# Paired fp32r score products and attention output divided in token layout, in a conditioned transformer block

**Profiler page.** One profiled execution on the slowest core, in us unless ns is written; L12 is line 12 of the kernel. 1 busy time (PEld: TensorE's weight loads), 2 busy tenths in 40 slices (PEclk: granted clock), 3 DMA queues, 4 the chain that ended last, 5 costly groups with the idle time before them and its releaser, 6 DMA issues.

```text
span 527.5 us, 7939 instructions
## 1 busy us (share of the span) xinstructions
PE 458.8 (87%) x2507; PEld 267.1 (51%) x2507; DVE 357.5 (68%) x592; ACT 240.2 (46%) x332; POOL 125.2 (24%) x129
## 2 busy tenths in 40 slices
PE   2876779999869989999779989999779989985796
PEld 1443112446737753446637753356647743345595
DVE  4997887664788786754878786745887786216623
ACT  1221117875143257874233267874233357860533
POOL 1545004244030004243031004333121022200300
PEclk9888559999979999999979999999989999998999
DMA  8975521012550023002550022012540030000001
GB/s 250 240 204 161 146 68 48 2 33 66 157 152 0 3 64 96 2 29 77 164 133 0 1 80 78 1 50 73 166 114 1 0 112 3 1 1 0 1 1 46
DMA packets 35756, 37.23 MB, mean 71 GB/s; under 512 B 4574, under 2 KB 33875, under 8 KB 35735
## 3 DMA queue, kind: packets, MB, share of 16 engines
q1 hardware_dynamic: 35735, 36.97, 25.0%
HBM read 27.26 MB, written 9.45 MB: 70 GB/s over the span
## 4 chain that ended last, share of the span: by engine, by line
PE 70%; DVE 16%; issue 5%; SPq 3%; ACT 2%; DMA 2%; POOL 1%; DVEq 0%; ACTq 0%
PE Cb L452 11%; PE B L651 10%; PE B L438 10%; PE A L408 9%; PE A L342 7%; DVE mx L926 3%; PE Db L630 3%; PE B L492 3%; PE Cb L630 3%; DVE mx L933 3%; PE Db L465 2%; DVE hMR L906 2%; DVE B L964 2%; DMA QS<-in_w_fc 2%; PE B L419 2%
## 5 line engine op out<-in xcount | busy, mean ns | idle before, releaser
L926 DVE TENSOR_REDUCE mx<-A 128x1 f32<-128x512 f32 x202 | 134.4, 688 | 43.3 <-PE A L408 43.3
L763 ACT ACTIVATE Pr<-B 128x1024 f32<-128x1024 f32 x128 | 127.2, 1019 | 60.2 <-PE B L438 59.5
L408 PE MATMUL A<-KS,QS 108*128 108x512 bf16 x202 | 79.7, 408 | 6.3 <-DVE mx L926 3.8
L438 PE MATMUL B<-QS,KS 111*128 111x512 bf16 x256 | 77.5, 388 | 2.9 <-DVE x L975 2.7
L452 PE MATMUL Cb<-Pr,V 128*32 128x512 f32 x512 | 68.2, 605 | 0.2 <-ACT Pr L763 0.2
L1170 POOL TENSOR_TENSOR mres<-mres,mr 16x128 f32<-16x128 f32 x16 | 6.7, 418 | 194.1 <-ACT mres L781 194.1
L408 PEld LDWEIGHTS A<-KS,QS 108*128 108x128 bf16 x202 | 19.8, 102 | 63.8 <-DVE mx L926 42.1
L651 PE MATMUL B<-W2H,oH 128*128 128x288 f32 x144 | 50.5, 351 | 0.0
L438 PEld LDWEIGHTS B<-QS,KS 111*128 111x128 bf16 x256 | 21.7, 102 | 47.5 <-ACT Pr L763 19.5
L651 PE MATMUL B<-W2L,oH 128*128 128x288 f32 x144 | 42.5, 295 | 0.0
L651 PE MATMUL B<-W2H,oL 128*128 128x288 f32 x144 | 42.3, 294 | 0.0
(11 more groups left out here) (166 smaller groups left out, 905.1 us busy)
## 6 DMA issues: line engine op xcount, KB each, us to landing
QS<-qk_scratch SPq DMA_DIRECT2D x96, 72.0 KB
KS<-qk_scratch SPq DMA_DIRECT2D x96, 72.0 KB
qk_scratch<-qk SPq DMA_DIRECT2D x16, 378.0 KB
xs<-in_x SPq DMA_DIRECT2D x4, 576.0 KB, 3.9
x<-in_x SPq DMA_DIRECT2D x4, 576.0 KB, 4.1
out<-x SPq DMA_DIRECT2D x8, 288.0 KB, 2.2
Pr<-in_w_ada SPq DMA_DIRECT2D x6, 216.0 KB, 5.1
QS<-in_w_fc SPq DMA_DIRECT2D x1, 1296.0 KB, 10.5
```

The source lines that it names most:

```text
L408: pe.matmul((A[n % 2] if bank is None else bank)[:, :], QS[0:QROWS, h, qb * P:(qb + 1) * P], KS[0:QROWS, h, :], start=True, stop=True).the ...
L438: i = pe.matmul(BB[u % 2][:, j, :], KS[0:MROW + 3, h, kb * P:(kb + 1) * P], QS[0:MROW + 3, h, :], start=True, stop=True)
L763: act.activation(Pr[:, u % 4, :, :], BB[u % 2][:, :, :], ACT.Exp, scale=SCALE).then_inc(ex, 1)
L926: dve.tensor_reduce(mx[:, g % 2, n:n + 1], (A[n % 2] if bank is None else bank)[:, :], AX, ALU.max, negate=True).then_inc(mxd, 1)
```

**Timings so far.**

| what | value |
|---|---|
| median of three runs | 527.93 us (526.86 to 531.01) |
| profiled execution | span 527.5 us; its own time is not listed apart from the runs |
| TensorE busy | 458.8 us, 87% |
| VectorE busy | 357.5 us, 68% |
| ScalarE busy | 240.2 us, 46% |
| GpSimd busy | 125.2 us, 24% |
| mean granted TensorE clock | 0.942 |
| chain that ended last | 70% TensorE, 16% VectorE |

**Task.**

```python
# B, L, C = 4, 512, 288; H = 16 heads of D = 18; FF = 1152; all float32
ada = silu(c) @ W_ada + b_ada
shift_msa, scale_msa, gate_msa, shift_mlp, scale_mlp, gate_mlp = split(ada, 6, axis=-1)
h = layernorm(x) * (1 + scale_msa) + shift_msa
qkv = (h @ W_qkv + b_qkv).reshape(b, l, 3, H, D)
scores = einsum('blhd,bmhd->bhlm', q * D ** -0.5, k)
o = einsum('bhlm,bmhd->blhd', softmax(scores), v).reshape(b, l, C)
x = x + gate_msa * (o @ W_proj + b_proj)
h = layernorm(x) * (1 + scale_mlp) + shift_mlp
x = x + gate_mlp * (gelu(h @ W_fc1 + b_fc1) @ W_fc2 + b_fc2)
```

**Change tried.** q and k are kept in two fp32r parts, and three pairs of parts are stacked on 54 rows. Even heads lie on partitions 0 to 63, odd heads on 64 to 127, and the two products of a pair of heads are issued one after the other on these row halves, into two banks. Row maxima are formed for two heads at once, in one pair of banks (`AA`, or `Cb` and `Db` together), by one reduction of 1,024 elements for each partition. The maxima are subtracted by two rows in place of three. The attention output is brought to token layout undivided, divided there into a dense tile `oN`, brought back in three chunks of channels and projected with 7 products of a token tile in place of 12. The third part of q and k, and the low part of the output on GpSimd, go.

```diff
-QROWS = 6 * D
+NPART = 2
+TERMS = ((0, 0), (0, 1), (1, 0))
+QROWS = len(TERMS) * D
 MROW = QROWS
+HALF = 64
+PG = N1 // 2
+NP = NG * PG
-        QS, KS = sb("QS", [P, H, L], bf16), sb("KS", [P, H, L], bf16)
+        QS, KS = sb("QS", [P, NPAIR, L], f32r), sb("KS", [P, NPAIR, L], f32r)
-        A = [ctx.enter_context(nc.psum_tensor(f"A{i}", [P, L], f32)) for i in range(2)]
+        AA = ctx.enter_context(nc.psum_tensor("A", [P, 2, L], f32))
+        A = [AA[:, i, :] for i in range(2)]
...
-        EARLY = 8
...
+        EARLY = 4
+        LATE = [(g, q) for g in (2, 3) for q in range(EARLY if g == 2 else 0, PG)]
+        SPREAD = LATE[2:]
+        LATE_AT = [LATE[:2]] + [SPREAD[len(SPREAD) * u // 14:len(SPREAD) * (u + 1) // 14] for u in range(14)] + [[]]
+        def late_bank(g, q):
+            return CDB if (g, q) == (2, EARLY + 1) else AA
...
-        def row_max(b, g, n, bank=None):
+        def pair_products(out, b, g, q):
+            h, qb = 2 * g + q // TT, q % TT
+            for par in range(2):
+                r = slice(HALF * par, HALF * par + QROWS)
+                i = nc.tensor.matmul(out[:, par, :], QS[r, h, qb * P:(qb + 1) * P], KS[r, h, :], start=True, stop=True)
+            i.then_inc(p1, 1)
+        def row_max(b, g, q, bank):
...
+            else:
+                pe.wait_ge(mxd, NP * b + PG * g + q)
+            pair_products(bank, b, g, q)
...
         def scores(b, g, u):
...
             for j in range(2):
-                h = g * G + 2 * hp + j
-                i = pe.matmul(BB[u % 2][:, j, :], KS[0:MROW + 3, h, kb * P:(kb + 1) * P], QS[0:MROW + 3, h, :],
+                r, h = slice(HALF * j, HALF * j + MROW + NPART), 2 * g + hp
+                i = pe.matmul(BB[u % 2][:, j, :], KS[r, h, kb * P:(kb + 1) * P], QS[r, h, :],
                               start=True, stop=True)
...
-        def sums(b, g):
-        def spread(b, g):
+        def to_tokens(b, g):
...
+            for qb in range(TT):
+                i = pe.transpose(Db[:, qb * P:(qb + 1) * P], oS[:, qb * P:(qb + 1) * P], ident[:, :])
+            i.then_inc(den, 1)
+        def to_channels(b, c, bank):
...
+            for qb in range(TT):
+                i = pe.transpose(bank[:, qb * P:(qb + 1) * P], oN[:, qb, c * P:(c + 1) * P], ident[:, :])
+            i.then_inc(ot, 1)
+        def project(b, t, c):
...
+            if c == KC:
+                return pe.matmul(o, o_rest[:, ts], WpR[:, :], start=False, stop=True)
+            for k, (x, w) in enumerate(((o_hi, WpH), (o_hi, WpL), (o_lo, WpH))):
+                i = pe.matmul(o, x[c][:, ts], w[:, c, :], start=(c == 0 and k == 0), stop=False)
...
+        def maximum(b, g, q, bank):
...
+            dve.tensor_reduce(mx[:, g % 2, :, q], bank[:, :, :], AX, ALU.max, negate=True).then_inc(mxd, 1)
...
         def normalize(b, g):
             dve, i = nc.vector, NG * b + g + 1
-            dve.wait_ge(rct, i)
-            dve.tensor_tensor(oS[:, :], oS[:, :], Db[:, :], ALU.mult).then_inc(om, 1)
+            o = Db[:, :].rearrange("p (q e) -> p q e", e=32)
+            dve.wait_ge(den, i)
+            dve.reciprocal(rec[:, :], o[:, :, D]).then_inc(rinv, 1)
+            dve.wait_ge(rinv, i)
+            dve.tensor_tensor(oN[:, :, g * G * D:(g + 1) * G * D].rearrange("p t (j d) -> p t j d", j=G),
+                              o[:, :, 0:D].rearrange("p (t j) d -> p t j d", j=G),
+                              rec[:, :].rearrange("p (t j) -> p t j", j=G).unsqueeze(3).to_broadcast([P, TT, G, D]),
+                              ALU.mult).then_inc(om, 1)
```

More of the change, by code:

```diff
@@ L43 @@
 PER = [len(range(i, QKT, QB)) for i in range(QB)]
-QROWS = 6 * D
+NPART = 2
+TERMS = ((0, 0), (0, 1), (1, 0))
+QROWS = len(TERMS) * D
 MROW = QROWS
+HALF = 64
+NPAIR = H // 2
+assert MROW + NPART <= HALF
 FM = FF // P
-BC = FM + QKT + NG
+NC = KC + 1
+BC = FM + QKT + NC
 U = 2 * TT
 N1 = G * TT
+PG = N1 // 2
+NP = NG * PG
+MROWS = 2 * NPART * 16
+STACK = 2 * len(TERMS) * 2 * 16
 def qk_rows(m):
@@ L187, in build @@
-        REST = [(g, n) for g in range(3) for n in range(EARLY if g == 2 else N1)][2:]
+        EARLY = 4
[4 more added lines that the diff above has]
+            return CDB if (g, q) == (2, EARLY + 1) else AA
+        REST = [(g, q) for g in range(3) for q in range(EARLY if g == 2 else PG)][1:]
@@ L188, in build @@
         MLP_P1 = [REST[len(REST) * m // FM:len(REST) * (m + 1) // FM] for m in range(FM)]
-        MLP_P1 = [u[-4:] + u[:-4] for u in MLP_P1]
+        MLP_P1 = [u[-2:] + u[:-2] for u in MLP_P1]
         ROWS_AT = 4
-        assert (0, N1 - 1) in sum(MLP_P1[:ROWS_AT], []) and (2, 0) in sum(MLP_P1[ROWS_AT + 1:], [])
+        assert (0, PG - 1) in sum(MLP_P1[:ROWS_AT], []) and (2, 0) in sum(MLP_P1[ROWS_AT + 1:], [])
         def load_gate(sp, b):
@@ L229, in front @@
                 sp.wait_ge(g_wp, 1)
-                sp.wait_ge(v_wp, 2)
+                sp.wait_ge(v_wp, 4)
                 sp.wait_ge(v_w2, 4)
-                sp.wait_ge(d_one, 16)
+                sp.wait_ge(v_one, 1)
+                ones(sp)
             if read[0] is not None:
@@ L238, in front @@
             parts_out(sp, b, 4)
+            if isinstance(b, int):
+                sp.wait_ge(d_one, 16 * 2)
             tiles_there(sp, count, 4)
@@ L243, in front, with ones, part @@
                 stacks(sp, g, read[g])
+        def ones(sp):
+            for r in (MROW, HALF + MROW):
+                sp.dma_start(KS[r:r + NPART, :, :].rearrange("p h (a t) -> p (h a) t", t=P).bitcast(f32),
+                             mr[0:NPART, 0, 0, :].bitcast(f32).unsqueeze(1).to_broadcast([NPART, NPAIR * L // P, P])).then_inc(d_one, 16)
         def stacks(sp, g, read):
             q0, k0 = g * G * D, (H + g * G) * D
-            def part(j, r0):
-                return scr[j, r0:r0 + G * D, :].rearrange("(h r) t -> r h t", r=D)
-            hs = slice(g * G, (g + 1) * G)
+            def part(j, r0, par):
+                return scr[j, r0:r0 + G * D, :].rearrange("(h s r) t -> s r h t", s=2, r=D)[par]
+            hs = slice(2 * g, 2 * g + 2)
             if read is not None:
                 sp.wait_ge(p2, read)
-            for i, (j, k) in enumerate(((0, 0), (0, 1), (0, 2), (1, 0), (1, 1), (2, 0))):
-                sp.dma_start(QS[i * D:(i + 1) * D, hs, :], part(j, q0)).then_inc(d_stk[g], 16)
-                sp.dma_start(KS[i * D:(i + 1) * D, hs, :], part(k, k0)).then_inc(d_stk[g], 16)
+            for i, (j, k) in enumerate(TERMS):
+                for par in range(2):
+                    rows = slice(HALF * par + i * D, HALF * par + (i + 1) * D)
+                    sp.dma_start(QS[rows, hs, :].bitcast(f32), part(j, q0, par)).then_inc(d_stk[g], 16)
+                    sp.dma_start(KS[rows, hs, :].bitcast(f32), part(k, k0, par)).then_inc(d_stk[g], 16)
         def body(sp, b, more):
@@ L388, in v_front @@
                   C, (hAR[:, ts], WqR[:, n])).then_inc(vv, 1)
-        def row_max(b, g, n, bank=None):
+        def pair_products(out, b, g, q):
+            h, qb = 2 * g + q // TT, q % TT
+            for par in range(2):
+                r = slice(HALF * par, HALF * par + QROWS)
+                i = nc.tensor.matmul(out[:, par, :], QS[r, h, qb * P:(qb + 1) * P], KS[r, h, :], start=True, stop=True)
+            i.then_inc(p1, 1)
+        def row_max(b, g, q, bank):
             pe = nc.tensor
[L393 to L396, removed]
+            if q == 0:
+                pe.wait_ge(d_stk[g], STACK * (b + 1))
+            if bank is CDB and g == 2:
@@ L411, in row_max_pair @@
[L411 to L420, removed]
+            elif bank is CDB:
+                pe.wait_ge(onl, NC * b)
+            elif (g, q) == (2, EARLY + 2):
+                pe.wait_ge(mxd, NP * b + PG * g + q - 1)
+            else:
+                pe.wait_ge(mxd, NP * b + PG * g + q)
@@ L528, in step_all @@
                     if u == 4 and g > 0:
-                        sums(b, g - 1)
-                    if u == 6 and g > 0:
-                        spread(b, g - 1)
+                        to_tokens(b, g - 1)
+                    if (g, u) == (2, 7):
+                        to_channels(b, 0, Db)
                     if u in (3, 5, 7):
@@ L538, in step_all @@
                 v_front(b + 1, 0)
-            sums(b, NG - 1)
-            def end_sums(t0):
-                for products in ((0, 1), (2,)):
-                    if t0 == 0:
-                        if products == (2,):
-                            pe.wait_ge(onl3, b + 1)
-                        else:
-                            pe.wait_ge(onh, NG * (b + 1))
-                    for t in (t0, t0 + 1):
-                        i = project(b, t, (NG - 1,), products)
-                i.then_inc(pj, 1)
-            project(b, 0, range(NG - 1))
-            spread(b, NG - 1)
-            project(b, 1, range(NG - 1))
-            project(b, 2, range(NG - 1))
-            end_sums(0)
-            project(b, 3, range(NG - 1))
-            end_sums(2)
+            to_tokens(b, NG - 1)
```

(121 more changed lines are left out.)

264 lines of the change are left out of this document (98 added, 166 removed).

**Forecast.** TensorE was taken to bound the changed stages until ScalarE binds. Four batches' 38 us (score and maxima pairs, sums, projection) and 9 us from MLP maxima made 47 us, less 7 for new waits: 488 us, between 470 and 512.

**Outcome.** Slower: a run takes 5.7% more time than it did.

The changed kernel took 558.99 us (median of four runs, 557.22 to 560.25) against 527.79 us, a ratio of 1.0572 with a 95% interval of 1.0535 to 1.0609: about 31 us slower, where 488 us was predicted. The profiled execution took 557.22 us, with a span of 555.4 us.

The account below looks back on a forecast made before the run.

Parts of the forecast that it names:

- New waits, 7 us: Row maxima: 7 us taken off the 47 us gain, as pairs have one pair of banks where single ones alternated.
- the way to 545 us: Maxima pairs: halves not overlapping, TensorE standing 0.4 us at each of 31 pairs, 12 us a batch lost; slower, chance 0.08.
- A pair saves 0.15 us: Scores and maxima: one 0.23 us stream saved, 0.07 given back; 5 us a batch from 32 score pairs.
- the forecast gain of 3 us in an MLP: MLP with the next batch's maxima: 19 maxima pairs save about 3 us, 9 us for three batches.
- Time taken from TensorE comes off the end: Second half of attention (TensorE busy 34.37 of 34.50 us) and MLP (41.58 of 46.00): TensorE savings shorten the kernel until ScalarE binds.

**Why the prediction was wrong.**

It said 488 us (470 to 512) by counting TensorE's time: pairs of products on row halves should overlap, fewer products remain, and TensorE bounds the stages. Of 47 us of gains, 33 were from the pairs; 7 us were taken off for new waits. The kernel took 559 us.

**The main cause** is the row maxima. They used to be formed one head at a time in two banks in turn, so TensorE filled one while VectorE emptied the other. Now two heads fill both banks at once, one reduction of 1.23 us empties them, and TensorE, which works in order, stands until it ends: its waits for these banks rose from 5.4 to 32.9 us, half of them in the MLPs and half in the first halves of the attention. With each reduction cut to half its columns, the kernel took 530.4 us, level with the 527.8 us before the change (that also shortens VectorE's own work, so it bounds the waits from above). The steps of the MLP, where most maxima are formed, grew from 4.27 to 4.88 us at full clock, and the three MLPs from 141.2 to 163.8 us.

**New waits, 7 us: the step that failed most.** The lost alternation of banks was named, and even priced at 12 us a batch as the way to 545 us, but taken as unlikely. It came true, although the halves do overlap: the waits grew by 27.5 us. In the MLP the change of shape came on top. With the second pair of each step moved behind the down projection the kernel took 553.2 us; with the pairs on all rows at the old place 563.5 us (5.4 of it a longer preamble); with both at once 542.6 us, and 17.7 of the 22.6 us lost in the MLPs were back. In steps at full clock, moving gave back 0.40 us of the 0.61 lost, whole rows alone nothing, since the shorter pair only lengthens the wait, and both 0.71. Outside these steps the granted clock differed between the runs (0.82 in the mean of the MLPs with the pair moved, 0.93 with both), so 17.7 us is the worth of the two together with a better clock.

**A pair saves 0.15 us: the term that was mis-sized.** Two products on row halves did stream together, as forecast: behind another pair, a pair took 0.23 us. But the prediction gave back only 0.07 us for the change of shape and the weights loaded in the open. Among products on the whole array, a pair of maxima costs 0.64 us (0.43 for itself, 0.21 in the gaps on both sides), more than the 0.46 us of two separate products before: 0.41 us were given back, and the forecast gain of 3 us in an MLP was a loss. In the second half of the attention a turn (two score pairs, the values and seven products of q and k) took 3.67 us against 3.61 before: 0.26 us a pair were given back, and the forecast gain was gone. Part of this may be the weights, which now take 0.20 us to load in place of 0.10; that was not run apart. So even with most of the waits gone (the halved reductions) the kernel was only level with the one before, and not 40 us faster.

**Time taken from TensorE comes off the end: right where TensorE is full.** In the second half of the attention, 99% busy before and after, 10.0 us in four batches of bringing the sums over and spreading them gave way to 6.6 us of transpositions, the pairs gave nothing, and the stage lost 2.8 us. With the scores back on whole rows a turn took 3.75 us, which is 2.7 us in 64 pairs, and the stage grew by 2.8 us.

**The clock: not thought of.** Two of the three tiles of values that stood behind the projection moved ahead of its end, TensorE stood idle ahead of the MLP, and the granted clock was then at half for about 17 us of an MLP's start, 7 us before the change. With that idle time filled by products that nobody reads, the kernel took 549.8 us, 9 us less. In the first halves of the attention the clock was lower too (0.84 in the mean against 0.98), and what that costs was not tried.

**What to carry to other kernels.**

Before two small products are joined into one wide one, look at who empties their banks: joining the products also joins the reductions, and the turn-taking of two banks is gone. Price a pair on part of the array with the gaps ahead of and behind it, between the neighbours that it will really have, over a whole turn of the loop and not from one row. When two costs sit in one step of an in-order engine, take both away in one run, and compare steps at the same granted clock: here one alone gave 0.40 us a step or none, and both gave 0.71.

**What was not expected of the hardware.**

- A pair of half-row products took 0.23 us behind another such pair, and 0.64 us among whole-array products in the MLP, where two whole-array products took 0.46 us.
- Work that nobody reads made a kernel 9 us faster, by the granted clock: 0.932 in the mean against 0.884.
- The clock did not come back at once with work: in the run with the moved pair TensorE was busy 4.58 of 5 us and then 5.00 of 5 us (277 to 287 us) at 0.50.
